# Decoder layer on eight cores: solver matrices in half-precision parts, one order table per engine

**Profiler page.** One profiled execution on the slowest core, in us unless ns is written; L12 is line 12 of the kernel. 1 busy time (PEld: TensorE's weight loads), 2 busy tenths in 40 slices (PEclk: granted clock), 3 DMA queues, 4 the chain that ended last, 5 costly groups with the idle time before them and its releaser, 6 DMA issues. The chain is left out here.

```text
span 397.3 us, 7805 instructions; the slowest of 8 cores (393.7 to 397.3 us)
## 1 busy us (share of the span) xinstructions
PE 369.1 (93%) x3017; PEld 294.5 (74%) x3017; DVE 239.3 (60%) x477; ACT 233.6 (59%) x496; POOL 249.1 (63%) x215
## 2 busy tenths in 40 slices
PE   6799888999999999999999988799999999998993
PEld 3788777899679977896569547678887887656881
DVE  1566895298775778555542355657855668454534
ACT  2669357844758435765335422768767757657750
POOL 0277789768897989769414712787956957231432
PEclk9589999999999999999999999899999999999998
DMA  7999040720033000042009709995999396500001
GB/s 156 323 302 277 25 158 2 200 107 2 0 102 114 2 2 2 0 135 81 0 2 270 233 4 217 332 241 162 148 267 268 86 250 138 157 13 1 2 0 53
DMA packets 11701, 48.04 MB, mean 121 GB/s; under 512 B 1296, under 2 KB 1808, under 8 KB 9872
## 3 DMA queue, kind: packets, MB, share of 16 engines
q1 hardware_dynamic: 11664, 47.54, 42.7%
HBM read 47.01 MB, written 0.52 MB: 120 GB/s over the span
## 5 line engine op out<-in xcount | busy, mean ns | idle before, releaser
L1221 POOL TENSOR_TENSOR w_low<-wp,w_high 128x512 fp32r<-128x512 f32 x31 | 40.1, 1309 | 23.8 <-ACT w_high L892 23.6
L574 PE MATMUL bank<-xh,w_high 128*128 128x256 f32 x192 | 43.5, 323 | 4.3 <-ACT w_high L892 3.4
L1721 POOL TENSOR_TENSOR rot<-rot 128x1024 f32<-128x1024 f32 (+1 forms) x16 | 29.3, 1840 | 28.5 <-DVE rot L1636 28.5
L574 PE MATMUL bank<-xl,w_high 128*128 128x256 f32 x192 | 37.1, 289 | 0.0
L574 PE MATMUL bank<-xh,w_low 128*128 128x256 f32 x192 | 37.0, 289 | 0.0
L574 PEld LDWEIGHTS bank<-xh,w_high 128*128 128x128 f32 x192 | 29.9, 200 | 5.8 <-issue 3.9
L817 PE MATMUL bank<-wo,at 128*128 128x512 f32 x64 | 33.9, 622 | 0.0
L1221 POOL TENSOR_TENSOR w_low<-wz,w_high 128x512 fp32r<-128x512 f32 x16 | 20.4, 1279 | 18.7 <-ACT w_high L892 18.7
L574 PEld LDWEIGHTS bank<-xl,w_high 128*128 128x128 f32 x192 | 29.9, 198 | 0.0
L574 PEld LDWEIGHTS bank<-xh,w_low 128*128 128x128 f32 x192 | 29.8, 198 | 0.0
L1634 DVE TENSOR_TENSOR rot<-bank,cosq 128x512 f32<-128x512 f32 x24 | 16.5, 686 | 17.3 <-PE bank L1459 15.7
(11 more groups left out here) (292 smaller groups left out, 1106.2 us busy)
## 6 DMA issues: line engine op xcount, KB each, us to landing
wp<-in_W_qkv SPq DMA_DIRECT2D x8, 512.0 KB, 12.6
wp<-in_W_qkv SPq DMA_DIRECT2D x4, 1024.0 KB, 13.3
wz<-in_W_z SPq DMA_DIRECT2D x4, 1024.0 KB, 8.6
wo<-in_W_out SPq DMA_DIRECT2D x4, 1024.0 KB, 8.6
wkq<-in_w_kc_q SPq DMA_DIRECT2D x4, 768.0 KB, 11.7
wkv<-in_WgT SPq DMA_DIRECT2D x6, 512.0 KB, 9.8
wp<-in_WqT SPq DMA_DIRECT2D x6, 512.0 KB, 9.6
wkv<-in_WuT SPq DMA_DIRECT2D x5, 512.0 KB, 8.5
```

What stands on the lines that cost most here:

```text
L574: ins = pe.matmul(bank, w[:, k, :], x[:, k, :], start=(k == 0 and part == 0), stop=(k == DC - 1 and part == 2))
L1221: pool.tensor_tensor(wl[n % RING], raw_tile(n), wh[n % RING].bitcast(F32), ALU.subtract).then_inc(g_wl, 1)
L1721: pool.tensor_tensor(rot[:, tiles], rot[:, tiles], rot2[:, tiles], ALU.add).then_inc(g_rope, 1)
```

**Old kernel.**

| what | before |
|---|---|
| time, median of 3 runs | 399.73 us |
| lowest and highest run | 399.21 and 445.47 us |
| profiled execution: time of its slowest core, core 5 | 397.3 us |
| spans of the eight cores in it | 393.7 to 397.3 us |
| busy in it: TensorE, VectorE, ScalarE, GpSimd | 369.1, 239.3, 233.6, 249.1 us |
| granted TensorE clock, mean of each die | 0.983 and 0.981 |
| bytes moved by the transfers | 48.04 MB, mean 121 GB/s |

**Task.**

```python
def step(S, inp):
    qt, kt, vt, gt, bt = inp
    S = S * jnp.exp(gt)[..., None, None]
    v_adj = (vt - jnp.einsum('bhk,bhkv->bhv', kt, S)) * bt[..., None]
    S = S + kt[..., None] * v_adj[..., None, :]
    o = jnp.einsum('bhk,bhkv->bhv', qt, S)
    return (S, o)
_, o = lax.scan(step, S0, (qs, ks, vs, gs, bs))
...
x = _layernorm(x + _L0_attn_ref(...), axis=-1)
x = _layernorm(x + _L0_xattn_ref(...), axis=-1)
x = _layernorm(x + _L0_ffn_ref(...), axis=-1)
```

**Change tried.** The matrix of the residual, I + m, is made by one maximum on VectorE against a constant that holds 1 on the diagonal and -3e38 off it, in place of a product and a sum on GpSimd. ScalarE rounds it to half precision, GpSimd subtracts to get the half-precision remainder, and `solve1` multiplies with the two parts, with w0 in half precision too. The same rounded part serves the merges of levels 1 and 2 in place of a masked copy, with the sign put into the evacuation. At level 0 of `lev_t` the second chunk adds its old value on VectorE, as the first did, where TensorE had copied it in by the identity and ScalarE evacuated the sum. The order tables are split into one for each engine, with other orders; the waits stay with the steps. The loads of the second sublayer have a new order. Right-hand sides are rounded in a step of their own (`right`), and group 1 turns its keys and values in other banks.

```diff
-         "strict": up.astype(np.float32), "ident16": np.eye(P, dtype=np.float16)}
+         "floor": np.where(i == t, np.float32(1.0), np.float32(-3e38)), "ident16": np.eye(P, dtype=np.float16)}
...
-    masks = masks[:2] + [masks[2] | masks[3]]
+    masks = masks[:2]
...
-LAYER_1 = """
-gate.0.0 pj.0.0.0 pj.0.0.1 pj.0.1.0 gate.0.1 tap.0.0 gate.0.2 conv.0.0.1 gate.0.3 gate.0.4 conv.0.0.2 split.2
...
+LAYER_1 = {
+    "tensor": """
+gate.0.0 pj.0.0.0 pj.0.0.1 pj.0.1.0 pj.0.1.1 gate.0.3 busy.0.0 pj.0.2.0 pj.0.2.1 pj.0.3.0 pj.0.3.1 pj.0.4.0 pj.0.4.1
+pj.0.5.0 pj.0.5.1 pj.0.6.0 pj.0.6.1 pj.0.7.0 pj.0.7.1 kv.0 decay.0.0 pj.1.0.0 pj.1.0.1 decay.0.1 ssq.0 pj.1.1.0
...
+    "scalar": """
+gate.0.0 gate.0.1 tap.0.0 tap.0.1 split.2 split.3 gate.0.4 tap.0.2 split.4 split.5 split.6 tap.0.3 silu.0.0 tap.0.4
+split.7 tap.0.5 silu.0.1 split.8 tap.0.6 silu.0.2 split.9 tap.0.7 kv.0 silu_q.0 squares.0 decay.0.0 tap.1.0 decay.0.1
...
+    "vector": """
+gate.0.0 gate.0.1 gate.0.2 conv.0.0.1 conv.0.0.2 conv.0.0.3 conv.0.1.1 conv.0.1.2 conv.0.1.3 pre.0 conv.0.2.1
...
+    "gpsimd": """
+split.2 split.3 split.4 split.5 split.6 split.7 pre.0 split.8 split.9 squares.0 krs.0 decay.0.0 decay.0.1 split.10
...
 LOADS_2 = """
-rope_table.0 rope_table.1 wr.0 wq.2 wk.1 wo.0 sign.3 wq.3 sign.4 wr.1 sign.5 wq.4 sign.6 wk.2 wo.2 wq.5 sign.7
-sign.8 wq.6 sign.9 wo.3 sign.10 sign.11 wk.3 sign.12 wr.2 wo.4 sign.13 sign.14 wr.3 sign.15 wq.7 sign.17 sign.16
-wo.5 wo.6 sign.18 sign.19 wo.7 sign.22 sign.20 sign.21 sign.23
+rope_table.0 rope_table.1 wq.3 wq.2 wr.0 wo.0 wk.1 sign.3 wq.4 wr.1 sign.4 sign.6 wk.2 wq.5 wo.2 wq.6 wr.2 sign.7
...
+rope_table.0 rope_table.1 wq.3 wq.2 wr.0 wo.0 wk.1 sign.3 wq.4 wr.1 sign.4 sign.6 wk.2 wq.5 wo.2 wq.6 wr.2 sign.7
+sign.5 wo.3 wk.3 wq.7 sign.8 wr.3 sign.9 sign.10 wo.4 sign.11 wo.5 sign.12 sign.13 sign.14 sign.15 wo.6 sign.16
...
-        mi, at = two("mi", [P, 2, HG, P]), two("at", [P, 2, HG, P])
+        mi, at = dec, two("at", [P, 2, HG, P])
+        mi_high, mi_low = (two(f"mi_{part}", [P, 2, HG, P], F16) for part in ("high", "low"))
         decb = at
-        mneg = [sb(f"mneg{n}", [P, 2, HG, P], F16) for n in range(3)]
+        mneg = [sb(f"mneg{n}", [P, 2, HG, P], F16) for n in range(2)]
...
-        w0, w, st = sb("w0", [P, HG, P]), sb("w", [P, HG, P]), sb("st", [P, HG, P])
+        w0, w, st = sb("w0", [P, HG, P], F16), sb("w", [P, HG, P]), sb("st", [P, HG, P])
...
                 def kv(f, q):
+                    keys, *values = (X, Y, Z) if f == 1 else (FA, FB, FC)
+                    if f == 0:
+                        pe.wait_ge(a_pre, 6)
                     pe.wait_ge(a_silu, f * 4 + 1)
...
-                    pe.wait_ge(g_mask, f * 4 + (2, 4, 4)[l])
                     if l == 0:
+                        pe.wait_ge(g_mask, f * 2 + 2)
                         pe.wait_ge(d_tt, f + 1)
                         pe.wait_ge(d_a, f * 2 + 2)
                         pe.wait_ge(d_tb, f * 2 + 2)
                     if l == 1:
-                        for s, n in ((d_T, 2 * f + 1), (a_T, f + 1), (d_TT, 3 * f + 1), (a_TT, 3 * f + 1)):
+                        pe.wait_ge(a_mh, f * 2 + 2)
+                        for s, n in ((d_T, 3 * f + 2), (d_TT, 4 * f + 2)):
                             pe.wait_ge(s, n)
...
-                                ins = pe.matmul(bk[b, h * w:(h + 1) * w], mneg[2][a, c, h, b], tf[a, c, h, a],
+                                ins = pe.matmul(bk[b, h * w:(h + 1) * w], mi_high[q][a, c, h, b], tf[a, c, h, a],
...
-                            bk = (FC, FB)[c]
-                            if c:
-                                pe.matmul(bk, ident16, tf[:, c].rearrange("p h t -> p (h t)"),
-                                          start=True, stop=True, skip_group_check=True)
                             for h in range(HG):
-                                ins = pe.matmul(bk[:, h * P:(h + 1) * P], tt[q][:, c, h, :], yl[:, c, h, :],
-                                                start=(c == 0), stop=True, skip_group_check=(c > 0))
+                                ins = pe.matmul((FC, FB)[c][:, h * P:(h + 1) * P], tt[q][:, c, h, :], yl[:, c, h, :],
+                                                start=True, stop=True)
                             ins.then_inc(p_T, 1)
                             if c == 1:
-                                pe.wait_ge(d_T, f * 2 + 1)
-                            bk = (FA, FC)[c]
-                            if c:
-                                pe.matmul(bk, ident16, tt[q][:, c].rearrange("p h t -> p (h t)"),
-                                          start=True, stop=True, skip_group_check=True)
+                                pe.wait_ge(d_T, f * 3 + 1)
                             for h in range(HG):
-                                ins = pe.matmul(bk[:, h * P:(h + 1) * P], yl[:, c, h, :], tt[q][:, c, h, :],
-                                                start=(c == 0), stop=True, skip_group_check=(c > 0))
+                                ins = pe.matmul((FA, FC)[c][:, h * P:(h + 1) * P], yl[:, c, h, :], tt[q][:, c, h, :],
+                                                start=True, stop=True)
                             ins.then_inc(p_TT, 1)
...
                 def solve1(i, q, c):
                     pe.wait_ge(a_w0, i * 2 + c + 1)
-                    pe.wait_ge(g_mi, i * 4 + c + 3)
+                    pe.wait_ge(g_lo, i * 2 + c + 1)
                     if c == 0:
                         wait(pe, d_x, i * 2 - 1)
                     else:
                         pe.wait_ge(d_tk, i + 1)
-                    heads_mm((Y, Z)[c], mi[q][:, c], w0, p_res)
+                    bk = (Y, Z)[c]
+                    for h in range(HG):
+                        for part in (mi_high, mi_low):
+                            ins = pe.matmul(bk[:, h * P:(h + 1) * P], part[q][:, c, h, :], w0[:, h, :],
+                                            start=part is mi_high, stop=part is mi_low)
+                    ins.then_inc(p_res, 1)
...
+                    keys, *values = (X, Y, Z) if f == 1 else (FA, FB, FC)
+                    act.activation(flat(kraw), keys, ACT.Copy).then_inc(a_k, 1)
                     for c in range(2):
                         act.wait_ge(p_v, f * 2 + c + 1)
-                        act.activation(flat(v[q][:, c]), (FB, FC)[c], ACT.Copy).then_inc(a_v, 1)
-                        if c == 0:
-                            act.activation(flat(r16[0]), FB, ACT.Copy).then_inc(a_r16, 1)
+                        act.activation(flat(v[q][:, c]), values[c], ACT.Copy).then_inc(a_v, 1)
+
+                def right(f, q):
+                    act.wait_ge(a_v, f * 2 + 1)
+                    wait(act, p_w0, f * 2 - 1)
+                    act.activation(flat(r16[0]), flat(v[q][:, 0]), ACT.Copy).then_inc(a_r16, 1)
 
                 def decay(f, q, c):
+                    wait(act, g_lo, f * 2)
...
-                    if l == 0:
-                        act.wait_ge(p_T, f * 3 + 2)
-                        act.activation(flat(tf[:, 1]), FB, ACT.Copy).then_inc(a_T, 1)
-                        act.wait_ge(p_TT, f * 6 + 2)
-                        act.activation(flat(tt[q][:, 1]), FC, ACT.Copy).then_inc(a_TT, 1)
...
+                def high(f, q):
+                    for c in range(2):
+                        act.wait_ge(d_mi, f * 2 + c + 1)
+                        act.activation(flat(mi_high[q][:, c]), flat(mi[:, c]), ACT.Copy).then_inc(a_mh, 1)
...
+                def plus_one(f, q):
+                    wait(dve, g_lo, f * 2)
+                    for c in range(2):
+                        dve.wait_ge(d_m, f * 2 + c + 1)
+                        wait(dve, a_mh, f * 2)
+                        dve.tensor_tensor(mi[:, c], m[:, c], floor.unsqueeze(1).broadcast_to([P, HG, P]),
+                                          ALU.max).then_inc(d_mi, 1)
...
-                        dve.tensor_copy(yl[rows, 0, :, 0:w],
-                                        FA[rows, 0:HG * w].rearrange("p (h t) -> p h t", t=w)).then_inc(d_y, 1)
+                        dve.tensor_scalar(yl[rows, 0, :, 0:w], FA[rows, 0:HG * w].rearrange("p (h t) -> p h t", t=w),
+                                          -1.0, None, ALU.mult).then_inc(d_y, 1)
...
-                        dve.wait_ge(p_T, f * 3 + 1)
-                        dve.tensor_tensor(tf[:, 0], tf[:, 0], heads(FC), ALU.add).then_inc(d_T, 1)
-                        dve.wait_ge(p_TT, f * 6 + 1)
-                        dve.tensor_tensor(tt[q][:, 0], tt[q][:, 0], heads(FA), ALU.add).then_inc(d_TT, 1)
+                        for c in range(2):
+                            dve.wait_ge(p_T, f * 3 + c + 1)
+                            dve.tensor_tensor(tf[:, c], tf[:, c], heads((FC, FB)[c]), ALU.add).then_inc(d_T, 1)
+                            dve.wait_ge(p_TT, f * 6 + c + 1)
+                            dve.tensor_tensor(tt[q][:, c], tt[q][:, c], heads((FA, FC)[c]), ALU.add).then_inc(d_TT, 1)
...
```

(95 more changed lines are left out.)

153 lines of the change are left out of this document (77 added, 76 removed).

**Outcome.** Change in run time: -0.47%.

| what | before | after |
|---|---|---|
| time, median of 20 runs each | 399.48 us | 397.56 us |
| ratio after to before, 95% interval | | 0.9953, 0.9941 to 0.9965 |
| profiled execution: slowest core, spans of the eight | 397.3 us, 393.7 to 397.3 | 398.7 us, 393.6 to 398.7 |
| mean span of a core over timed executions (before: those run beside the experiments) | 396.1 us | 394.4 us |
| busy in it: TensorE, VectorE, ScalarE, GpSimd | 369.1, 239.3, 233.6, 249.1 us | 365.5, 250.1, 232.2, 229.5 us |

The kernel became 0.5% faster, 1.9 us; 1.3% was forecast.

A forecast was written before the change was run, and what follows sets the result against it. The prediction took TensorE's queue as the bound from 60 to 220 us: 399.7 - 5.7 (products gone) + 1.6 (serial additions) - 1.0 (new orders) = 394.6 us, range 387.5 to 401.5.

The forecast's parts named there:

- TensorE bounds the stretch: From 60 to 220 us, the recurrent solver with its projections: TensorE busy 157.0 of 160 us, so savings must leave its queue.
- The saving of 5.7 us: TensorE's queue in the solver: cheaper residual products and eight identity copies gone, together 5.7 us less.
- 2.5 us for the residual: Residual product on TensorE: 64 single-precision records of 8.7 us become 64 half-precision ones of 6.2 us, saving 2.5 us.
- 3.2 us for eight identity products: Before a merge: eight TensorE products copying a 128x512 tile by the identity go, saving 3.2 us.
- Two additions in series on VectorE: Serial merge: two additions one behind the other, 1.4 us per group, mostly filled by projections; charged 0.4 us each, 1.6 us.
- Relief on GpSimd: GpSimd loses some 20 us of work, busy 120 of 160 us; its results were hardly waited for, so nothing counted.
- The new orders: Mostly 20 to 60 and 220 to 260 us, where TensorE idles 3.5 and 6.3 us; counted as one us won.
- the new steps on VectorE and ScalarE: In the solver: VectorE's maxima and additions add 11 us on 99 of 160 busy; VectorE and ScalarE have slack.
- The way to slower that the prediction named: New VectorE and second-layer load orders open gaps: 2 us a group in the Jacobi chain, 3 us at layer start; near 406 us.

**Why the prediction was wrong.**

**The main cause.** The change is two changes of opposite sign. Take the solver of the first sublayer, from its first key transpose to the first product of the second sublayer, on a core whose clock did not fall. It took 205.9 us before and 204.2 us after. With the old products put back (the residual in single precision, the second chunk of level 0 summed on TensorE) and only the new orders kept, it took 209.5 us. So the new arithmetic won up to 5.3 us, and the new orders, with the new steps in them (the maximum, the rounding, the GpSimd step), lost up to 3.6 us: TensorE was as busy as before, 197.4 against 197.7 us, but idle for 12.2 us in place of 8.2. Putting the products back also put two evacuations on ScalarE in places that lengthened TensorE's waits by 1.7 us, so the loss is 1.9 to 3.6 us and the gain 3.6 to 5.3 us. The net gain of the stretch was 1.7 us, and 1.9 us were measured at the end (399.48 to 397.56 us).

**TensorE bounds the stretch: nearly right.** TensorE was busy 157.0 of 160 us, and the prediction took its queue for the bound. 3.5 us of products that nobody reads, added to the kernel before, cost 2.2 us, not 3.5, and in the changed kernel 1.5 us of the same stretch. The residual alone, put back in single precision, cost 3.0 us for 3.7 us of work.

**The saving of 5.7 us: right in sum, by two errors that cancel.** The terms, 2.5 us for the residual and 3.2 us for eight identity products, came from busy time. From start to start the residual fell from 7.3 to 3.6 us, 3.7 in place of 2.5, and the identity products took 1.8 us in place of 3.2: a 128x512 product is followed after 0.21 to 0.23 us, though its record is 0.38 us long. That the sum came to 5.5 us is luck. The Trainium skill, TensorE: Matmul & The Clock Gate, section Back-to-back issue gap, puts the isolated gap at N / 2.4 + 2.5 ns, about 216 ns for 512 columns; the trace agrees with it, and not with the 131 ns that the same section gives for a sustained stream.

**Two additions in series on VectorE, charged 1.6 us: too much.** No wait of TensorE for the second chunk's additions was found in the changed kernel. But the identity products that went gave less than their 1.8 us: about 1.1 us of them had run while TensorE waited for VectorE to read the first chunk out of a bank, and that wait is now bare, 1.3 us in four groups. With level 0 put back on TensorE and ScalarE the stretch grew by 2.1 us; 1.8 us of products, less 1.1 us that fill the wait, and 1.7 us of longer waits for ScalarE make 2.4 us, near that.

**Relief on GpSimd, counted as nothing: not tested alone.** Its load fell from 119.8 to 99.4 of 160 us, and no shorter wait of TensorE was found for it. One wait for GpSimd is new, 0.8 us for the low part of a weight.

**The new orders, counted as 1 us won, and the new steps on VectorE and ScalarE, counted as nothing: the step that failed.** Together they lost 1.9 to 3.6 us. The two other terms of the forecast, 5.7 us of work less 1.6 us for the additions, make 4.1 us; the runs give 5.5 less 1.1, or 4.4 us. The stretch gained 1.7 us where 5.1 us were forecast, so about 2.7 us went to the orders and steps, where 1 us was forecast to be won. The prediction weighed the orders by TensorE's idle time at the two ends, 20 to 60 and 220 to 260 us, and took the middle, 157 of 160 us busy, as safe. That middle had been filled by the old order. In group 1 an output projection stood between the first merge's two steps and covered a cast on VectorE; in the new order TensorE waits there for 0.56 us. Other waits of 0.7 to 1.1 us are new along the stretch: for a right-hand side that VectorE makes, for a low part from GpSimd, for a cast at a merge's end. From the last Jacobi product to the third merge's first products the four groups took 42.1 us before, 46.8 us with the old products in the new orders, and 44.5 us in the changed kernel (medians over the cores, summed). The way to slower that the prediction named was this one, orders that open gaps, but it looked for them in the Jacobi chain and at the second sublayer's start. There the Jacobi chain's waits for VectorE's sum stayed at 6.0 us, and with the second sublayer's old tables the mean span was 393.8 us against 394.4, no worse.

What stays open is how the loss divides between the orders and the new steps. The orders had to find room for a maximum and a rounding, and the old order had none at two places tried: the new arithmetic took 408.6 us in it with these steps inside the merge, and a mean span of 413.7 us, against 396.1 before, with the maximum in the Jacobi chain. One new dependency is of neither kind: the matrix now lies in the tile of the decay, so ScalarE's next decay has to wait for GpSimd's step. TensorE's waits of 0.6 us for the decay and 0.7 us for the transposed keys are new, and no run takes them apart. So it isn't shown that another order would have kept the 4.4 us, nor that the old order was the better one for the new arithmetic.

**The clock, not in the prediction.** The new order thins TensorE near 69 us: from 66 to 80 us it is busy 12.2 us where it was 13.8. On five of eight cores the granted clock fell from 2.4 to 1.2 GHz there (0.88 over the 14 us, 0.76 where it fell for twice as long), on none before. One fall lengthened the stretch by 1.1 us on three cores and 0.6 us on one (205.3 and 204.8 against 204.2), the double one by 2.0. With seven products that nobody reads put into the gaps, 1.5 us of work, the clock stayed at 1.00 there on all cores and the stretch at 204.1 to 204.3 us on seven of them. The Trainium skill, TensorE: Matmul & The Clock Gate, section What's actually happening, says that the clock depends on how busy TensorE has been of late; this agrees. The falls are those of the one profiled execution, timed at 400.5 us where the median is 397.56 us; how much of the median they cost isn't shown. In return the kernel before had a fall near 236 us on three cores, which the changed one has on none.

**What to carry to other kernels.**

Where a change brings new arithmetic and a new order together, price them apart: keep the new order and put the old work back, and see that what you put back doesn't delay a third engine. A stretch in which the bounding engine is 98% busy is a property of the order as much as of the work, and a new order can lose there what the work saves. Price matmuls from start to start, not by busy time. After thinning an engine's queue look at its clock on every core: 1.5 us of unread products in the gaps here cost nothing in the stretch and kept the clock up.

**What the runs showed of the hardware.**

- A 128x512 half-precision product by the identity lasts 0.38 us in the trace and lets the next start after 0.21 to 0.23 us. A 128x128 product in two half-precision parts takes 0.11 us of the queue, in single precision 0.20 to 0.23 us.
- A fall of the granted clock to 1.2 GHz near 69 us cost a core 0.6 to 1.1 us. It came on five cores of eight in one execution of the changed kernel, and on five of eight in one of the kernel with the same first sublayer and the old second one; with seven more products in the gaps ahead of it, it came on none.
- 3.5 us of work added to an engine that was busy 157 of 160 us cost 2.2 us, and 1.5 us put into known gaps cost nothing in the stretch on seven cores of eight.
